# Column halves and one filler fewer in a recurrence, and a woven last part unrolled over its chunks

## The diff under test

In the spiking stage the first expert matmul alternates between its two row halves, and the second is cut into two column halves (64 output rows each). In the recurrence the state's matmuls are cut into column halves in the same way, and there are three fillers instead of four. In the woven part the loop becomes straight code over 8 chunks, each stream has its own start per chunk and a scale for its tags, the head of attention is a stream of its own that stands in the round of the chunk before, and the last output matmuls, residual and statistics are another that stands in the round after. Two buffers of k, v and the turned rows take the place of one.

```diff
-                    for half in range(2):
-                        rows = slice(64 * half, 64 * half + 64)
-                        for e in range(2):
+                    for e in range(2):
+                        for half in range(2):
+                            rows = slice(64 * half, 64 * half + 64)
...
-                            last = nc.tensor.matmul(bk[1 + b][:, e * MD:(e + 1) * MD], ehT[lane][:, 2 * e + half, b * P:(b + 1) * P],
-                                                    ew2[:, 2 * e + half, :], start=half == 0, stop=half == 1)
+                            for side in range(2):
+                                last = nc.tensor.matmul(bk[1 + b][64 * side:64 * side + 64, e * MD:(e + 1) * MD],
+                                                        ehT[lane][:, 2 * e + half, b * P + 64 * side:b * P + 64 * side + 64],
+                                                        ew2[:, 2 * e + half, :], start=half == 0, stop=half == 1)
...
-    BUSY = 4
+    BUSY = 3
...
-                    last = nc.tensor.matmul(bk[:, m * B:(m + 1) * B], wa[:, k, m * P:(m + 1) * P], z[:, k, :],
-                                            start=False, stop=m == KD - 1 and k == KD - 1, skip_group_check=True)
+                    for half in range(2):
+                        rows = slice(64 * half, 64 * half + 64)
+                        last = nc.tensor.matmul(bk[rows, m * B:(m + 1) * B], wa[:, k, m * P + 64 * half:m * P + 64 * half + 64], z[:, k, :],
+                                                start=False, stop=m == KD - 1 and k == KD - 1, skip_group_check=True)
...
-    def iterations(eng, q, n, l):
-
-        woven(l(0))
-        woven(n(0), l(1))
-        with eng.Fori(0, NCH - 2) as i:
-            woven(q(i), n(i + 1), l(i + 2))
-        woven(q(NCH - 2), n(NCH - 1))
-        woven(q(NCH - 1))
+    TQ, Q0 = 68.0, 98.0
+    Q_AT = [Q0 + TQ * c for c in range(NCH)]
+    L_AT = [(0.0, 0.78), (47.0, 0.78)] + [(96.0 + 56.0 * (c - 2), 0.9) for c in range(2, NCH)]
+    N_AT = [(49.0, 0.6), (97.0, 0.68)] + [(max(L_AT[c][0] + 57.0, Q_AT[c] - 108.0), 0.87) for c in range(2, NCH)]
...
+    def timed(steps, at, scale=1.0):
+
+        for tag in steps:
+            yield at + scale * tag
+
+    def chunks(work, at):
+
+        for c in range(NCH):
+            yield from timed(work(c), *at[c])
...
+    def all_chunks(q, h, n, l, e=nothing):
+
+        woven(chunks(e, [(at, 1.0) for at in Q_AT]), chunks(q, [(at, 1.0) for at in Q_AT]), chunks(h, [(at, 1.0) for at in Q_AT]), chunks(n, N_AT), chunks(l, L_AT))
...
-    AT = [7.3, 21.8, 36.3, 50.8]
+    AT = [17.0 * p for p in range(4)]
...
+        def heading(c):
+            PE, ACTS, DVE, POOL = seen_by("head", c)
+            done = own_signals("head", 0)
+            before = seen_by("mqa", c - 1)[1]
+            yield head_at(c, -30.0, AT[2] + 3.5 - TQ)
+            if c:
+                pe.wait_ge(*before("o1"))
...
+            for k in range(KD):
+                for b in range(BC):
+                    last = nc.tensor.transpose(VALUES[:, (k * BC + b) * P:(k * BC + b + 1) * P], cn4[:, b, k * P:(k + 1) * P], ident[:])
+            last.then_inc(*done("cT"))
...
+            yield head_at(c, -2.5, AT[3] + 8.6 - TQ)
+            pe.wait_ge(*ACTS("q0"))
+            project(c, 1, VALUES, done)
...
-        iterations(pe, attention, quantised, cell)
+
+        def ending(c):
+            done = own_signals("end", 0)
+            yield TQ + 5.5
+            attention_out(c, 3, done)
+            yield TQ + 7.6
+            forward_out(c, 6, done)
+            forward_out(c, 7, done)
+
+        all_chunks(attention, heading, quantised, cell, ending)
```

More of the change, by code:

```diff
@@ L701, in chunk @@
                         pe.wait_ge(*DVE(f"h{n - 2}"))
-                    for half in range(2):
-                        rows = slice(64 * half, 64 * half + 64)
-                        for e in range(2):
+                    for e in range(2):
+                        for half in range(2):
+                            rows = slice(64 * half, 64 * half + 64)
                             last = nc.tensor.matmul(bk[pair_bank(n, half)][:, e * TOK:(e + 1) * TOK], ew1[rows, 2 * n + e, :],
                                                     contT[lane][rows, :], start=True, stop=True)
-                        last.then_inc(*done(f"h{n}{half}"))
+                            if e:
+                                last.then_inc(*done(f"h{n}{half}"))
                     yield
@@ L1661, in own @@
         return tuple(Steps(sem(f"{name}_{engine}_steps")) for engine in ("tensor", "scalar", "vector", "gpsimd"))
-    LS, NS, QS4 = own("mlstm"), own("bit"), own("mqa")
-    STREAMS = {"mlstm": LS, "bit": NS, "mqa": QS4}
+    LS, NS, HS4, QS4, ES4 = own("mlstm"), own("bit"), own("head"), own("mqa"), own("end")
+    STREAMS = {"mlstm": LS, "bit": NS, "head": HS4, "mqa": QS4, "end": ES4}
     def stream(st, pe, act, dve, pool):
@@ L1678, in begin_streams @@
     def begin_streams(eng, engine):
-        for s in (LS, NS, QS4):
+        for s in (LS, NS, HS4, QS4, ES4):
             eng.sem_inc(s[engine].sem, LEAD)
     def streams_done(eng):
-        for s in QS4:
-            eng.wait_ge(s.sem, s.all("mqa"))
+        for st in ("mqa", "end"):
+            for s in STREAMS[st]:
+                eng.wait_ge(s.sem, s.all(st))
     def woven(*parts):
-        due = [[next(p), p] for p in parts]
+        due = [[at, p] for p in parts for at in [next(p, None)] if at is not None]
         while due:
@@ L1696, in woven, with nothing, head_at @@
                 due[first][0] = when
-    def iterations(eng, q, n, l):
-        woven(l(0))
-        woven(n(0), l(1))
-        with eng.Fori(0, NCH - 2) as i:
-            woven(q(i), n(i + 1), l(i + 2))
-        woven(q(NCH - 2), n(NCH - 1))
-        woven(q(NCH - 1))
+    TQ, Q0 = 68.0, 98.0
[8 more added lines that the diff above has]
+            yield from timed(work(c), *at[c])
+    def nothing(c):
+        yield from ()
+    def all_chunks(q, h, n, l, e=nothing):
+        woven(chunks(e, [(at, 1.0) for at in Q_AT]), chunks(q, [(at, 1.0) for at in Q_AT]), chunks(h, [(at, 1.0) for at in Q_AT]), chunks(n, N_AT), chunks(l, L_AT))
+    def head_at(c, early, late):
+        return early if c == 0 else late
     LW = weights["mlstm"]
@@ L1798, in block_program @@
     ORDER_P = range(PAIRS)
-    AT = [7.3, 21.8, 36.3, 50.8]
+    AT = [17.0 * p for p in range(4)]
     Q_DVE_PAIR = ["add{0}", "max{0}", "add{1}", "max{1}", "rec{0}", "g{0}", "f{0}", "rec{1}", "copy{0}", "g{1}", "f{1}"]
[L1801 to L1805, removed]
+    stream("head", pe=["cT", "v", "k", "xT", "q0", "q1"], act=["k", "v", "prep0", "prep1", "q0", "q1"], dve=["cT", "xT"], pool=[])
+    stream("mqa", pe=[n for p in ORDER_P for n in [f"S{2 * p}", f"S{2 * p + 1}", f"F{2 * p}"] + [f"q{p + 2}"] * (p < 2)
+                      + [f"mo{p - 1}", f"ff{2 * p - 2}", f"ff{2 * p - 1}"] * (p > 0) + [f"T{2 * p}", f"T{2 * p + 1}", f"F{2 * p + 1}", f"PV{p}"]],
+           act=[n for p in ORDER_P for n in [f"exp{2 * p}", f"th{2 * p}", f"exp{2 * p + 1}"] + [f"q{p + 2}"] * (p < 2)
               + [f"copy{2 * p + 1}", f"th{2 * p + 1}", f"o{p}"]],
-           dve=["cT", "xT"] + [n.format(2 * p, 2 * p + 1) for p in ORDER_P for n in Q_DVE_PAIR] + ["res"] + LN_DVE,
-           pool=[f"norm{t}" for t in range(UNITS)] + ["rstd"])
+           dve=[n.format(2 * p, 2 * p + 1) for p in ORDER_P for n in Q_DVE_PAIR],
+           pool=[f"norm{t}" for t in range(UNITS)])
+    stream("end", pe=["mo3", "ff6", "ff7"], act=[], dve=["res"] + LN_DVE, pool=["rstd"])
     def quantise_pe():
@@ L1983, in quantised, with project @@
             down(1)
+        def project(c, g, dst, done):
+            for m in range(2):
+                mm = 2 * g + m
+                for k in range(KD):
+                    last = nc.tensor.matmul(dst[:, m * TOK:(m + 1) * TOK], q_w[:, k, mm * P:(mm + 1) * P], xT4[c % 2][:, k, :],
+                                            start=k == 0, stop=k == KD - 1)
+            last.then_inc(*done(f"q{g}"))
+        def heading(c):
[5 more added lines that the diff above has]
+                pe.wait_ge(*before("o1"))
+            else:
+                pe.wait_ge(w_loaded["mqa"], 16)
+            pe.wait_ge(*seen_by("bit", c)[2]("cn1"))
+            for k in range(KD):
+                for b in range(BC):
+                    last = nc.tensor.transpose(VALUES[:, (k * BC + b) * P:(k * BC + b + 1) * P], cn4[:, b, k * P:(k + 1) * P], ident[:])
+            last.then_inc(*done("cT"))
+            yield head_at(c, -28.0, AT[2] + 5.6 - TQ)
+            pe.wait_ge(*DVE("cT"))
+            for b in range(BC):
+                for k in range(KD):
+                    last = nc.tensor.matmul(VALUES[:, TOK + b * HD:TOK + (b + 1) * HD], cnT[:, k, b * P:(b + 1) * P], v_w[:, k, 0:HD],
+                                            start=k == 0, stop=k == KD - 1)
+            last.then_inc(*done("v"))
+            for k in range(KD):
```

(136 more changed lines are left out.)

80 lines of the change are left out of this document (23 added, 57 removed).

## What the kernel has to compute

```python
# layer 0, feed-forward: spiking mixture, 8 experts
spikes = sigmoid(x @ enc_w + enc_b)
cont = spikes @ s2c_w + s2c_b
eh = relu(einsum('nd,edh->neh', cont, e_w1) + e_b1)
eo = einsum('neh,ehd->ned', eh, e_w2) + e_b2
moe_out = einsum('ned,ne->nd', eo, comb)          # comb: top 2 of 8

# layer 1, mixer: a recurrence over 128 tokens
def step(carry, xs):
    r, state = carry
    qt, kt, vt = xs
    r = decay * r + kt * vt
    inp = (qt * r).reshape(B, D) @ Wi.T + bi
    gate = sigmoid(inp @ Wg.T + bg)
    blended = gate * state + (1.0 - gate) * inp
    state = tanh(blended @ A.T + inp @ Bm.T)
    return (r, state), state @ Wo.T + bo

# the last part: layer 2 (mLSTM, then bit-linear feed-forward), layer 3's mixer
x = x + mlstm(layernorm(x), ctx)                  # decay matrix, 4 heads
x = x + bitlinear(silu(bitlinear(h, w_gate)) * bitlinear(h, w_up), w_down)
q, k, v = xn @ Wq, *split(cn @ Wkv)               # 16 query heads, one k and v
attn = softmax(einsum('bhid,bjd->bhij', q, k) + mask)
out = merge(attn @ v) @ Wout
val, gate = split(xn @ W1)
x = x + out + silu(gate) * val @ W2
```

## The kernel as it stood

| | |
|---|---|
| median of 3 runs | 2755.55 us (2751.11 to 2762.95) |
| the profiled execution | 2763.39 us, span 2761.6 us |
| mean granted TensorE clock | 0.785 |
| PE busy | 2088.1 us (76%) |
| DVE, ACT, POOL busy | 1053.3, 697.1, 585.8 us |
| chain that ended last | PE 42%, issue 31%, POOL 8%, DMA 7%, DVE 7% |
| recurrence's loop | about 837 to 1303 us |
| woven last part | about 1895 to 2690 us |

### Its profile

The page is one execution under the profiler, slowest core; times in us unless marked ns, Lnnn a source line. Parts: engine busy times, 40 slices in busy tenths (PEclk is TensorE's granted clock), DMA queues, the critical chain, the costliest instruction groups (busy, mean ns, idle before and its releaser), DMA issues.

```text
span 2761.6 us, 35608 instructions
## 1 busy us (share of the span) xinstructions
PE 2088.1 (76%) x10559; PEld 1601.3 (58%) x10646; DVE 1053.3 (38%) x2807; ACT 697.1 (25%) x2187; POOL 585.8 (21%) x680
## 2 busy tenths in 40 slices
PE   6888888777579999999532177762487788878878
PEld 5666667666457777777322155541366666666666
DVE  3454443444430000000653311113566667566532
ACT  2232332222220000000210022221144334433335
POOL 1122220000000000000266666660111111111111
PEclk9999997888775555555665599985598999999999
DMA  2000010000020000000111177754000000000000
GB/s 102 4 8 4 4 55 32 0 0 0 23 77 0 0 0 0 0 0 0 61 55 30 13 199 200 200 140 152 21 12 3 14 14 14 8 10 2 3 1 31
DMA packets 83249, 102.84 MB, mean 37 GB/s; under 512 B 25824, under 2 KB 71776, under 8 KB 82400
## 3 DMA queue, kind: packets, MB, share of 16 engines
q1 hardware_dynamic: 66320, 84.44, 9.5%
q0 software_dynamic: 16864, 17.71, 3.6%
HBM read 84.56 MB, written 17.76 MB: 37 GB/s over the span
## 4 chain that ended last, share of the span: by engine, by line
PE 42%; issue 31%; POOL 8%; DMA 7%; DVE 7%; ACT 3%; POOLq 0%; DVEq 0%; SPq 0%; ACTq 0%; another core or an unknown queue 0%
PE bank L1008 7%; PE bank L1001 7%; PE bank L409 4%; DMA space<-normalised_rows,gather_rows 3%; POOL slot_table L1454 3%; PE bank L415 2%; PE bank L996 2%; POOL space L2271 2%; DMA routed_sum<-space,scatter_rows 2%; PE bank L977 1%; PE bank L402 1%; PE bank L2041 1%; PE bank L425 1%; PE bank L1389 1%; PE bank L2027 1%
## 5 line engine op out<-in xcount | busy, mean ns | idle before, releaser
L1001 PEld LDWEIGHTS bank<-space,w_even 128*128 128x128 f32 x1024 | 247.9, 332 | 46.3 <-issue 34.5
L1008 PE MATMUL bank<-zrow 128*128 128x512 bf16 x441 | 212.3, 629 | 13.6 <-issue 13.6
L1001 PE MATMUL bank<-space,w_even 128*128 128x16 f32 x1024 | 219.8, 355 | 0.2 <-DVE space L1138 0.2
L1138 DVE TENSOR_TENSOR space<-space 128x32 f32 (+1 forms) x127 | 24.4, 192 | 448.5 <-ACT space L1074 448.5
L265 POOL TENSOR_TENSOR rstd<-veps,mhalf 128x2 f32 (+1 forms) x41 | 28.5, 700 | 675.5 <-DVE veps L252 656.9
L2271 POOL TENSOR_TENSOR space<-space 128x512 f32<-128x512 f32 x64 | 66.5, 1039 | 412.5 <-DVE space L2526 412.1
L1454 POOL DMA_INDIRECT slot_table<-space x128 | 131.6, 1028 | 90.9 <-issue 39.3
L1074 ACT ACTIVATE space<-bank 128x32 f32 (+1 forms) x128 | 25.2, 197 | 440.7 <-PE bank L1001 440.7
L2183 ACT ACTIVATE space<-space 128x128 f32<-128x128 f32 x256 | 99.3, 390 | 130.3 <-DVE space L2522 130.2
L2027 PE MATMUL bank<-xnT,w_even 128*128 128x256 f32 x512 | 130.6, 401 | 0.0
L1008 PEld LDWEIGHTS bank<-zrow 128*128 128x128 bf16 x504 | 81.1, 180 | 69.1 <-issue 68.9
(11 more groups left out here) (361 smaller groups left out, 4453.1 us busy)
## 6 DMA issues: line engine op xcount, KB each, us to landing
space<-in_w_gate_up SPq DMA_DIRECT2D x32, 768.0 KB, 4.6
space<-in_w_down SPq DMA_DIRECT2D x32, 256.0 KB, 5.0
ctxT<-in_ctxT SPq DMA_DIRECT2D x24, 256.0 KB, 2.7
w_even<-in_w_mqa SPq DMA_DIRECT2D x1, 5380.0 KB, 18.3
routed_sum<-zrow SPq DMA_DIRECT2D x2, 2176.0 KB, 11.5
space<-in_w_down SPq DMA_DIRECT2D x32, 128.0 KB, 5.5
space<-routed_sum SPq DMA_DIRECT2D x16, 256.0 KB, 3.3
w_odd<-in_w_spike SPq DMA_DIRECT2D x1, 3253.0 KB, 12.7
```

The source lines that it names most:

```text
L1001: last = nc.tensor.matmul(bk[:, m * B:(m + 1) * B], wa[:, k, m * P:(m + 1) * P], z[:, k, :], start=False, stop=m == KD - 1 and k == KD - 1 ...
L1008: nc.tensor.matmul(bank[7][:, 0:512], zrow_b[:, 0:P], zrow_b[:, 0:512], start=True, stop=True)
```

## Measured

The kernel now needs 13.1% less time.

The kernel after the change takes 2397.97 us (median of 8 runs, 2391.39 to 2403.95) against 2757.25 us before (8 runs, 2747.95 to 2770.11): a ratio of 0.8692, 95% interval 0.8671 to 0.8713, and 359 us less, where 130 us less was forecast. One thing has to be known to read the numbers that follow: the executions of the kernel before fall in two groups, 33 of 38 timed at 2748 to 2772 us (mean granted clock, where recorded, 0.78 to 0.79) and 5 at 2535 to 2546 us (0.86), and those that the ratio above rests on are all of the first.

A forecast was written before the change was run, and what follows sets the result against it. TensorE was taken to bound the recurrence, and the plan to bound TensorE in the woven part. 2755 - 54 (filler) - 5 (halves) - 70 (woven part) = 2626 us; predicted 2,625 us, range 2,545 to 2,690.

The forecast's parts named there:

- no clock to lose: Recurrence: granted clock 0.50 and core 97% busy, so no loss of clock was counted as a risk; no size given.
- One filler fewer: Recurrence: three fillers in place of four save about 0.43 us in each of 126 looped steps, 54 us.
- Column halves: State's matmuls cut in two: about 1.6 us against 1.7 us at clock 0.50; nothing in recurrence, 5 us in spiking stage.
- such an overlap: Recurrence: half-width loads of the two column sides overlapping, up to 0.85 us more per step, outside the sum.
- The woven part: Six loop rounds lose 8 us each and the two unlooped rounds 11 us each, 70 us.
- a chunk's head made early: Woven part: hides the 6.74 us wait at each round's head on VectorE's turned rows.
- free phases: Woven part: each stream's own start fills other gaps with the next chunks' work; no separate size.
- The feared stalls of straight code: Woven part: unrolled code and worse-fitting order stall engines 10 us more per chunk, about 2,775 us; slower by over 0.5%: 0.04.
- The sum: Whole kernel: 2755 less 54 (filler), 5 (spiking stage's halves) and 70 (woven part) gives 2626 us.

## Review

### Why the prediction was wrong

The main cause is TensorE's clock in the recurrence. It was 0.50 before (1.2 GHz) and is 1.00 after (2.4 GHz), and with the old recurrence this alone takes the loop from 467 us to 254 us, 213 of the 359 us. The kernel before can itself run at the full clock and seldom does: 5 of its 38 timed executions took 2535 to 2546 us and 33 took 2748 to 2772 us. The 359 us split by stage like this, in the two traces and in this order (in us; the other stages together grew by 2):

| part | before | after | gain |
|---|---|---|---|
| recurrence's loop: the clock, old matmuls and fillers | 467 | 254 | 213 |
| recurrence's loop: column halves and three fillers, at the full clock | 254 | 205 | 49 |
| spiking stage | 310 | 273 | 36 |
| woven part | 787.5 | 725 | 62 |

Some 10 of the spiking stage's 36 us are a loss of clock in the one traced execution of the kernel before: in five other traces of the uncut stage it took 298 to 300 us.

**The clock: the step that failed.** The prediction read a granted clock of 0.50 with TensorE 97% busy and concluded that there was "no clock to lose". There was one to win. The trace of the kernel before holds the sign: the loop began at 1.00, ran one step in 1.92 us, and fell to 0.50 before the third while TensorE had no gap. Nothing in the next 460 us of 97% busy time brought the clock back. The low clock is not a property of the loop's work: the same instructions ran at 1.00 from end to end, in 254 us, in four other traces.

What holds the clock there was tried part by part. Six fillers with full columns held it (one run, loop 298 us). Four fillers with column halves held it (one run, 229 us), and three fillers with column halves, the changed kernel, in all eight runs (205 us in its trace). Three fillers with full columns lost it in all five runs (414 us; with the rest of the change in place the kernel then took 2612.12 us in the median, against 2397.97 us), and column halves without fillers lost it in the one run (252 us). Four fillers with full columns, the old recurrence, stand between: lost in 33 of 38 runs of the kernel before, kept in 9 of 13 with the later woven loop written out, in 6 of 6 with the rest of the change around it, and in 5 of 5 with the spiking stage's edit alone, which took the whole kernel from 2762.66 to 2515.83 us. The kernel before took 2753.83 to 2772.46 us in all its nine runs beside these five. So for the old recurrence something outside it decides, and the edit of the stage ahead of it is enough; the new recurrence kept the clock in every run. Why the same instructions, entered 22 to 38 us earlier, keep the clock is open. The traces give one lead: where the old recurrence lost the clock (one trace) it had risen from 0.50 only 7 us before the loop, and where it kept it (four traces) it had stood at 1.00 for 17 us. This is not shown to be the cause, since six fillers kept the clock after the late rise too. Whether code that comes later moves the odds is open as well: in the one session with many runs of both, 8 of 12 with the later loop written out kept the clock, against 5 of 19 of the kernel before, which may be chance.

The Trainium skill, TensorE: Matmul & The Clock Gate, Part 1, says that the window of the monitor behind the clock runs freely and does not start afresh with a kernel, so that the point of a change varies from run to run. The two groups of times of one and the same kernel agree with that, and so do the traces: kernels with the same instructions up to the loop saw the clock rise 7 us before it in some and 17 us before it in others. No run here shows the monitor itself.

**One filler fewer, forecast 54 us.** Right for the low clock: with one filler fewer alone the loop lost 53 us. But in the changed kernel the step runs at the full clock, where the loads wait 0.43 us for VectorE's product; with column halves in both, four fillers gave a loop of 229 us and three one of 205 us, so the filler is worth 24 us there.

**Column halves, put at nothing in the recurrence and 5 us in the spiking stage.** The second step that failed. At a clock of 1.00 eight full loads took 0.97 us and the sixteen half loads that replace them 0.55 us; at 0.50 it was 1.78 against 0.94 us (in the changed kernel with full columns, and in the one without fillers). The same columns were loaded in little over half the time, as if the loads of the two sides ran side by side; no run cuts the columns without alternating the sides, so that the overlap is what brings it is argued. The prediction had named such an overlap as a chance of more, up to 0.85 us per step, and left it out of its sum. Its estimate came from a group of half-width loads in the woven part, 0.85 us for sixteen, whose matmuls have 128 moving columns; the recurrence's have 16, and beside the spiking stage's, with 64, sixteen took 0.48 us (7.69 us for 256). In the spiking stage the halves took the second expert matmul from 14.51 to 7.69 us a pass, 27 us over the four passes where 5 us were forecast; the first pass of the traced execution, which had lost the clock midway, went from 25.09 to 7.69 us. The Trainium skill, TensorEngine Tiling, Key Properties, says that different tiles can load weights and multiply in parallel; the 0.97 against 0.55 us agrees.

**The woven part, forecast 70 us.** Near: 62 us between the two traces, and 62 to 71 us in the four traces that have the new woven part. The wait at each round's head on VectorE's turned rows went from 40.9 to 21.0 us in total, and the waits on GpSimd's normalising from 34.6 to 4.6 us, as a chunk's head made early and free phases should do. The feared stalls of straight code did not come: written out in its old order, the part took 772.5 us, 15 us less than as a loop, so the new order brought most of the gain, some 47 of the 62 us.

**The sum.** The changed kernel with full columns and three fillers, which loses the clock, took 2612.12 us in the median, near the 2,625 us of the forecast. That is in part luck: it lacks the recurrence's halves, and the spiking stage gained over 20 us where 5 us stood in the sum. With the halves at a clock of 0.50 a step would lose about another 1.78 - 0.94 = 0.84 us, an estimated 106 us over 126 steps and some 2,506 us for the kernel, below the forecast range. So even without the clock the sum was too cautious, by the gain of the halves that it had left out.

### What to carry to other kernels

Read the granted clock at the entry of a long loop as well as in it: where it starts at 1.00 and falls, take the loop's time from the steps ahead of the fall as a second outcome, here 126 x 1.92 = 242 us (254 us measured) beside 467 us, and give it a chance of its own. Time such a kernel in many executions before a gain is put down to an edit, since an edit of another stage moved this loop by 213 us without touching it. Where a matmul with few moving columns (here 16 and 64) is paced by its fp32 weight loads, try cutting it in two column halves: here that took 0.97 us down to 0.55 us and 14.51 us down to 7.69 us.

### What the runs showed that was not expected

- TensorE lost its clock while it was gapless: in the recurrence, and in the spiking stage's second expert matmul in full columns, whose first pass went from 1.00 to 0.50 and took 25.09 us, where later passes at 1.00 took 14.51 us. Five other traces of the same matmul show no such loss.
- More filler work made the kernel faster: six fillers in place of four took 2589.18 us against 2750.76 us, because the loop kept its clock.
- Sixteen loads of 64 columns took less time than eight of 128 columns at the same clock: 0.55 against 0.97 us.
